# A graph network on one core: 13 of 202 quads of the relation pass made by one-hot products instead of gathered

## What was changed

13 quads (42, 54, ... 186) are gathered neither by GpSimd nor by SyncE. Their rows come about on the core. In the twelve quads before each of them TensorE works on it in parts, right behind its four usual products of a quad: in parts 0 to 7 a product of each of the 25 node blocks, now kept in `nodes`, with a one-hot matrix of 128 x 512 (which picks the source nodes' rows), and in parts 9 and 10 the eight relations, each four products of 128 x 128 of the masked rows with the relation's weight. VectorE makes the 25 one-hot matrices and the 8 masked copies, and writes the result into the ring. SyncE loads the quad's indices, spread over all partitions, between the rows of its own tiles. The turning of the ids at the start of the pass is moved to one set per quad, from one per four quads. The two groups of semaphores for transfers out and in become one.

```diff
-END_AT = SET_AT + 4 * SETS + 4
+END_AT = SET_AT + SETS + 2
+DENSE_STEP = 12
+DENSE_FROM = END_AT + 11
+DENSE = tuple(range(DENSE_FROM + DENSE_STEP, LAST_Q - 2, DENSE_STEP))
+DENSE_TILES = tuple(QUAD * q + j for q in DENSE for j in range(QUAD))
+DENSE_HOTS, DENSE_MASKS = 5, 3
+DENSE_PARTS = tuple(range(-(-NB * i // 8), -(-NB * (i + 1) // 8)) for i in range(8))
+DENSE_REL = {9: range(0, NREL // 2), 10: range(NREL // 2, NREL)}
...
+        dense0 = SPAN * F
+        dense_hot = work[:, dense0:dense0 + DENSE_HOTS * QUAD * P].rearrange("p (r e) -> p r e", e=QUAD * P)
+        dense0 += DENSE_HOTS * QUAD * P
+        dense_mask = work[:, dense0:dense0 + DENSE_MASKS * QUAD * P].rearrange("p (r e) -> p r e", e=QUAD * P)
+        dense0 += DENSE_MASKS * QUAD * P
+        dense_key = work[:, dense0:dense0 + 2 * QUAD * P].rearrange("p (r e) -> p r e", e=QUAD * P).bitcast(I32)
+        dense0 += 2 * QUAD * P
+        dense_src = work[:, dense0:dense0 + QUAD * P]
+        dense_rel = work[:, dense0 + QUAD * P:dense0 + 2 * QUAD * P]
+        dense_row = work[:, dense0 + 2 * QUAD * P:dense0 + 3 * QUAD * P]
...
         def landed(n, q):
 
             k = q % QUADS
             rows = [[min(QUAD, T_REAL - QUAD * r) - sum(t // QUAD == r for t in beside_tiles)
-                     for r in range(k, NQ_FULL, QUADS)] for beside_tiles in (SIDE, SIDE_ATT, SIDE_ATT)]
-            return 16 * (sum(sum(r) for r in rows[:n]) + sum(rows[n][:q // QUADS + 1]))
+                     for r in range(k, NQ_FULL, QUADS)] for beside_tiles in (SIDE + DENSE_TILES, SIDE_ATT, SIDE_ATT)]
+            return sent(k) + 16 * (sum(sum(r) for r in rows[:n]) + sum(rows[n][:q // QUADS + 1]))
...
+            def load_keys(k):
+
+                if k >= 2:
+                    sp.wait_ge(dense_read, k - 1)
+                sp.dma_start(dense_key[:, k % 2, :],
+                             dense_all[k].rearrange("(o e) -> o e", o=1).to_broadcast([P, QUAD * P]))\
+                    .then_inc(dense_in[k % 2], 16)
+
             for i, q in enumerate(ORDER):
+                if i == NQ_FULL // 2:
+                    sp.wait_ge(tiles_set, 1)
+                if 0 <= i - NQ_FULL // 2 < len(DENSE):
+                    k = i - NQ_FULL // 2
+                    with nc.allow_non_contiguous_dma("the indices of four tiles, one after the other"):
+                        sp.dma_start(dense_all[k].rearrange("(j p) -> p j", p=P),
...
+            keys = list(range(len(DENSE)))
             for i, t in enumerate(SIDE):
                 if t // QUAD >= QUADS:
                     sp.wait_ge(agg, at_agg["1"] + QUAD * (t // QUAD + 1) - SPAN)
                 for g in range(0, P, BODY):
+                    if keys and DENSE[keys[0]] - 2 * DENSE_STEP <= t // QUAD - QUADS + 2 * g // BODY:
+                        load_keys(keys.pop(0))
                     _, rows = nc.values_load_multi_w_load_instructions(
                         side_rows[i:i + 1, g:g + BODY], engines=[ENG.SP], min_val=0, max_val=NB * P * NREL - 1,
                         skip_runtime_bounds_check_because="the indices point to rows of the table")
                     for j in range(BODY):
                         sp.dma_start(row_ring[g + j:g + j + 1, t % SPAN, :], rel_table[bass.ds(rows[j], 1), :])\
                             .then_inc(side_in[i % 4], 16)
+
+            for k in keys:
+                load_keys(k)
...
-                    if t not in SIDE:
+                    if t not in SIDE and q not in DENSE:
                         nc.gpsimd.indirect_dma_start(
                             row_ring[:, t % SPAN, :], None, rel_table,
-                            bass.IndirectOffsetOnAxis(ap=idx_b[:, t:t + 1], axis=0)).then_inc(quad_in[q % QUADS], 16)
...
-                    held["rows"] = part_rows(1, i, REL_PARTS[i], lambda b: H[:, b, :])
+                    held["rows"] = part_rows(1, i, REL_PARTS[i], lambda b: nodes[:, b, :])
...
+            def dense_part(k, s):
+
+                if not 0 <= k < len(DENSE):
+                    return
+                if s == 0:
+                    pe.wait_ge(ends_copied, 5)
+                    pe.wait_ge(dense_set, k)
+                for b in DENSE_PARTS[s] if s < len(DENSE_PARTS) else ():
+                    n = k * NB + b
+                    pe.wait_ge(hot_rdy, n + 1)
+                    nc.tensor.matmul(spare_bank, nodes[:, b, :], dense_hot[:, n % DENSE_HOTS, :],
+                                     start=(b == 0), stop=(b == NB - 1)).then_inc(hot_used, 1)
+                for r in DENSE_REL.get(s, ()):
+                    n = k * NREL + r
+                    if r == 0:
+                        pe.wait_ge(row_rdy, k + 1)
+                        nc.tensor.matmul(spare_bank, nil[:, 0:P], rep(nil[:, 0:P], QUAD), start=True, stop=False)
+                    pe.wait_ge(mask_rdy, n + 1)
+                    for j in range(QUAD):
+                        ins = nc.tensor.matmul(spare_bank[:, j * P:(j + 1) * P],
+                                               dense_mask[:, n % DENSE_MASKS, j * P:(j + 1) * P], w_rel[:, r, :],
+                                               start=False, stop=False)
+                    if r == NREL - 1:
+                        ins = nc.tensor.matmul(spare_bank, nil[:, 0:P], rep(nil[:, 0:P], QUAD), start=False, stop=True)
+                    ins.then_inc(mask_used, 1)
+
             pe.wait_ge(h_out, 2 * NB)
             pe.wait_ge(h_out_act, NB)
             zero_blocks(True)
             for q in range(NQ_FULL):
                 if q % QUAD == 0:
                     blocks = blocks_of(ENG.PE, 0, QUAD * q, BODY)
-                    if 0 <= q - SET_AT < 4 * SETS:
-                        turn_ids((q - SET_AT) // 4)
-                    if 0 <= q - END_AT < 20:
-                        spread_ends((q - END_AT) // 4)
+                if 0 <= q - SET_AT < SETS:
+                    turn_ids(q - SET_AT)
+                if 0 <= q - END_AT < 10 and (q - END_AT) % 2 == 0:
+                    spread_ends((q - END_AT) // 2)
                 pe.wait_ge(oh_rdy, at_oh["1"] + q + 1)
-                pe.wait_ge(quad_in[q % QUADS], landed(0, q))
+                if q in DENSE:
+                    pe.wait_ge(dense_set, DENSE.index(q) + 1)
+                else:
+                    pe.wait_ge(quad_dma[q % QUADS], landed(0, q))
                 for i, t in enumerate(SIDE):
                     if t // QUAD == q:
                         pe.wait_ge(side_in[i % 4], 16 * P * (i // 4 + 1))
@@ -1392,6 +1475,7 @@
                                            rel_oh[:, q % REL_BUFS, j, :], row_ring[:, (QUAD * q + j) % SPAN, :],
                                            start=False, stop=False)
                 ins.then_inc(agg, QUAD)
+                dense_part(*divmod(q - DENSE_FROM, DENSE_STEP))
...
+            def dense_quad(k):
+
+                q, at = DENSE[k], QUAD * (DENSE[k] % QUADS)
+                dve.wait_ge(dense_in[k % 2], 16 * (k // 2 + 1))
+                tmp = [dense_mask[:, i, :].bitcast(I32) for i in range(2)]
+                V.tensor_scalar(tmp[0], dense_key[:, k % 2, :], 3, None, ALU.arith_shift_right)
+                V.tensor_scalar(tmp[1], dense_key[:, k % 2, :], NREL - 1, None, ALU.bitwise_and).then_inc(dense_read, 1)
+                drain()
+                V.tensor_copy(dense_src, tmp[0])
+                V.tensor_copy(dense_rel, tmp[1])
+                drain()
+                for b in range(NB):
+                    n = k * NB + b
+                    if n >= DENSE_HOTS:
+                        dve.wait_ge(hot_used, n - DENSE_HOTS + 1)
+                    V.tensor_scalar(dense_hot[:, n % DENSE_HOTS, :], dense_src, thr[:, b:b + 1], node_no[:, 0:1],
+                                    ALU.subtract, ALU.is_equal).then_inc(hot_rdy, 1)
+                dve.wait_ge(hot_used, (k + 1) * NB)
+                V.tensor_copy(dense_row, spare_bank).then_inc(row_rdy, 1)
+                drain()
+                for r in range(NREL):
+                    n = k * NREL + r
+                    if n >= DENSE_MASKS:
+                        dve.wait_ge(mask_used, n - DENSE_MASKS + 1)
+                    V.scalar_tensor_tensor(dense_mask[:, n % DENSE_MASKS, :], dense_rel, float(r), dense_row,
+                                           ALU.is_equal, ALU.mult).then_inc(mask_rdy, 1)
+                dve.wait_ge(mask_used, (k + 1) * NREL)
+                dve.wait_ge(agg, at_agg["1"] + QUAD * (q + 1) - SPAN)
+                V.tensor_copy(row_ring[:, at:at + QUAD, :], spare_bank.rearrange("p (j c) -> p j c", c=P))\
+                    .then_inc(dense_set, 1)
+            for i in range(TABS):
+                dve.wait_ge(tab_out[i], 16 * tab_at[1][i])
+            for k in range(len(DENSE)):
+                dense_quad(k)
```

More of the change, by code:

```diff
@@ L114 @@
 assert BODY * HEADS == P and CHUNKS == 3
+assert not set(SIDE) & set(DENSE_TILES) and DENSE_STEP > max(DENSE_REL)
+assert SPAN * F + (DENSE_HOTS + DENSE_MASKS + 2 + 2 + 1) * QUAD * P <= T * REC
```

(52 more changed lines are left out.)

## The program it belongs to

```python
edge_index = jnp.stack([src, dst])
h = jnp.maximum(_layernorm(x, axis=-1), 0.0)
x = x + _L0_gnn_ref(h, L0_gnn_weight, L0_gnn_bias, ..., edge_weight, src, dst)
h = jnp.maximum(_layernorm(x, axis=-1), 0.0)
x = x + _L1_gnn_ref(h, L1_gnn_weight, src, dst, edge_type_8)
h = jnp.maximum(_layernorm(x, axis=-1), 0.0)
x = x + _L2_gnn_ref(h, edge_index, L2_gnn_att)
h = jnp.maximum(_layernorm(x, axis=-1), 0.0)
x = x + _L3_gnn_ref(h, edge_index, edge_attr_32, ...)

def _L1_gnn_ref(h, weight, src, dst, rel):
    hw = jnp.einsum('ni,rio->nro', h, weight)
    msg = hw[src, rel]
    return jax.ops.segment_sum(msg, dst, num_segments=h.shape[0])
```

## Baseline

| | before |
|---|---|
| time, median of 3 runs | 4614.77 us |
| the profiled execution's span | 4605.0 us |
| GpSimd busy | 3189.0 us (69%) |
| TensorE busy | 2941.2 us (64%) |
| VectorE busy | 2123.5 us (46%) |
| ScalarE busy | 1501.2 us (33%) |
| chain that ended last, largest parts | GpSimd 32%, issue 11%, TensorE 2% |
| the relation pass's gathers (L803), x793 | from 1456.1 to 2454.7 us, 758.1 us busy |

### Profiler output for the unedited kernel

One profiled execution on the slowest core, in us unless ns is written; L12 is line 12 of the kernel. 1 busy time (PEld: TensorE's weight loads), 2 busy tenths in 40 slices (PEclk: granted clock), 3 DMA queues, 4 the chain that ended last, 5 costly groups with the idle time before them and its releaser, 6 DMA issues. The chain is left out here.

```text
span 4605.0 us, 71613 instructions
## 1 busy us (share of the span) xinstructions
PE 2941.2 (64%) x16123; PEld 2544.2 (55%) x16123; DVE 2123.5 (46%) x5357; ACT 1501.2 (33%) x3920; POOL 3189.0 (69%) x3265
## 2 busy tenths in 40 slices
PE   5765555544946334344335898898886777777777
PEld 5765544444943333333334787787674666566665
DVE  8853333323633000000003555555556777777777
ACT  3231111110005333333334444444443344444442
POOL 1657777777832777777776777777773777777774
PEclk7577677766977555555555666666767788888788
DMA  3563333336943222222223444444442555555553
GB/s 99 189 159 134 128 127 134 120 126 219 337 134 133 54 53 54 52 54 54 54 54 99 108 112 113 110 115 109 116 109 80 158 160 160 164 158 163 157 163 92
DMA packets 272714, 565.71 MB, mean 123 GB/s; under 512 B 74992, under 2 KB 94473, under 8 KB 271372
## 3 DMA queue, kind: packets, MB, share of 16 engines
q0 software_dynamic: 118272, 277.27, 22.4%
q1 hardware_dynamic: 143954, 270.69, 17.8%
q10 hardware_dynamic: 10090, 13.23, 1.0%
HBM read 410.30 MB, written 149.98 MB: 122 GB/s over the span
## 5 line engine op out<-in xcount | busy, mean ns | idle before, releaser
L803 POOL DMA_INDIRECT work<-rel_table,idx_b x793 | 758.1, 956 | 376.2 <-issue 371.7
L787 POOL DMA_INDIRECT msgs<-work,idx_a x806 | 816.1, 1013 | 286.2 <-issue 240.2
L818 POOL DMA_INDIRECT work<-kv_table,idx_a x795 | 763.2, 960 | 279.6 <-issue 277.7
L818 POOL DMA_INDIRECT work<-gat_table,idx_a x795 | 756.9, 952 | 260.7 <-issue 260.3
L1391 PE MATMUL banks<-work,arena 128*128 128x128 f32 x1616 | 382.6, 417 | 601.1 <-DMA work<-rel_table,idx_b 456.8
L894 ACT ACTIVATE arena<-iota,dst_local 128x128 f32<-128x128 f32 x1616 | 513.9, 389 | 562.7 <-PE banks L1140 549.2
L1391 PEld LDWEIGHTS banks<-work,arena 128*128 128x128 f32 x1616 | 335.9, 310 | 653.2 <-issue 653.2
L1153 PE MATMUL banks<-work,arena 128*128 128x136 f32 x3232 | 651.6, 364 | 33.4 <-DVE work L1551 28.5
L1153 PEld LDWEIGHTS banks<-work,arena 128*128 128x128 f32 x3232 | 587.5, 263 | 98.6 <-issue 82.5
L1019 ACT ACTIVATE arena<-iota,dst_local 128x128 f32<-128x128 f32 x808 | 257.2, 389 | 541.5 <-PE banks L1391 541.5
L1140 PE MATMUL banks<-nil 128*128 128x272 bf16 x1616 | 418.1, 351 | 0.0
(11 more groups left out here) (327 smaller groups left out, 4667.6 us busy)
## 6 DMA issues: line engine op xcount, KB each, us to landing
work<-msgs SPq DMA_DIRECT2D x105, 516.0 KB, 6.2
attr<-turned_all SPq DMA_DIRECT2D x204, 256.0 KB
turned_all<-work SPq DMA_DIRECT2D x202, 256.0 KB, 3.8
w_rel<-turned_all SPq DMA_DIRECT2D x200, 256.0 KB
work<-rel_table SPq DMA_DIRECT2D x1664, 0.5 KB
bn<-gat_table SPq DMA_DIRECT2D x1408, 0.5 KB
bn<-kv_table SPq DMA_DIRECT2D x1408, 1.0 KB
msgs<-work,idx_a POOLq DMA_INDIRECT x806, 2.5
```

Of the source, the lines that this page charges most:

```text
L787: nc.gpsimd.indirect_dma_start(msgs_all, bass.IndirectOffsetOnAxis(ap=idx_a[:, t:t + 1], axis=0), msg_ring[:, t % SPAN, :], None).then_inc ...
L803: nc.gpsimd.indirect_dma_start(row_ring[:, t % SPAN, :], None, rel_table, bass.IndirectOffsetOnAxis(ap=idx_b[:, t:t + 1], axis=0)).then_in ...
L818: nc.gpsimd.indirect_dma_start(ring[:, t % SPAN, :], None, table, bass.IndirectOffsetOnAxis(ap=idx_a[:, t:t + 1], axis=0)).then_inc(quad_i ...
```

## Expected

The prediction took GpSimd's gathers and SyncE's tile loop to bound the relation pass almost equally. Its terms, 70 + 15 - 28 = 57 us slower, gave 4670 us, range 4605 to 4750.

## Measured

Change in run time: +0.38%.

The changed kernel took 4631.71 us (median of 5 runs, 4627.56 to 4638.35) against 4614.77 us (median of 5 runs) for the kernel before: ratio 1.0038, 95% interval 1.0027 to 1.0049, so it is slower by 17 us. The profiled execution took 4625.8 us against 4605.0 us.

The account below looks back on a forecast made before the run.

Parts of the forecast that it names:

- two loops: Relation pass: GpSimd's gathers, 74 us for 15 quads, and SyncE's tiles, 73 us, bound it almost equally.
- GpSimd's saving of 65 us: Relation pass: the change removes 52 gathers of 1.26 us from GpSimd, 65 us, but leaves SyncE its 13 tiles.
- TensorE's part of the loop: Four quads that SyncE's loop holds: new products make 15.5 us of 8.3, 7 us more in 10 turns, 70 us.
- the low clock after each stand: TensorE behind each stand in the relation pass: with SyncE's loads of indices, some 15 us more.
- a mean clock of 0.75: TensorE in SyncE's loop: three parts of a dense quad take 10 us at 0.7 to 0.8, the share 15.5 us.
- TensorE would catch up at the end: End of the relation pass: 14 quads in the ring done in some 30 us for 58, giving back 28 us.
- VectorE is nearly idle: Relation pass: VectorE is nearly idle here; no us were added for its new work.
- The strongest way to the other side: Relation pass: SyncE's loop doesn't hold TensorE, full clock, 65 us saved but for some 10, 4560 us; faster given 0.15.

## Afterwards

### Why the forecast had the right cause and the wrong size

The main cause of the measured outcome, 4631.7 us against 4614.8 us: taking 52 gathers from GpSimd moved the pass onto another loop that was already as long, and TensorE's new products (for the dense quads, the 13 that are made on the core) made that loop longer. SyncE fetches 13 tiles of the pass row by row, 64 us each, and may start the next only when TensorE has done four more quads. The change puts TensorE's new products between those quads, so SyncE's wait grew from 10.1 to 13.3 us in the mean, and the loop of 15 quads from 73 to 77 us (to 78.5 us in the mean of eight turns with products in each), while the gathers need only some 70 us for it (54 of 1.29 us). With the products left out SyncE's wait was 9.8 us and the kernel took 4577 us beside 4600 us for the one before. With the products kept whole, but 10 dense quads in place of 13 and placed so that none fell into those quads, it was 9.1 us and the kernel took 4568 us beside 4604 us.

Point by point:

- That two loops, GpSimd's gathers (74 us for 15 quads) and SyncE's tiles (73 us), bounded the pass almost equally before the change: right. With two more gathers and two fewer tiles for SyncE the kernel before became slower, by 0.14%; with 11 more gathers by 0.26%.
- That GpSimd's saving of 65 us (52 gathers) would not be seen, since SyncE keeps its 13 tiles: right. TensorE's stands for SyncE's tiles rose from 142 to 285 us, and GpSimd waited 51 us for the ring instead of 5 us.
- That TensorE's part of the loop would grow by 7 us in each of 10 turns, 70 us, and that 15 us more would come from the low clock after each stand and from SyncE's loads of indices: this is the term that was mis-sized, and the step that failed. SyncE's 12 waits in all were 159.5 us for 121.0 us (one of them 18.1 us before the change, the other eleven 9.4 us in the mean), 38 us more, or 3.8 us in each of the 10 turns instead of 7, and this holds the low clock behind each stand already. Its own work rose from 63.3 to 64.0 us a tile, 8 us in 13. Together 47 us were measured for 85 us forecast; SyncE's last transfer went from 2401.0 to 2450.7 us, and 3 us of that is a later start of the pass.
- The reason of the wrong size is the clock; this is worked out from rows, and no run held the clock. The forecast priced four quads and three parts of the new work (one comes behind each quad) at a mean clock of 0.75, 15.5 us, from the busy attention passes. The stretch had 0.84 to 0.85. After a stand of 24 us the first quad ran at 1.2 GHz (2.07 us) and the three products behind it between the levels (4.07 us); those that follow ran at 2.4 GHz, with 1.05 us for a quad and 2.74 us for three products of 512 columns. The whole, from the first quad to SyncE's release, took 13.8 us there, of which some 2.3 us are the slow start. In the Trainium skill, page "TensorE: Matmul & The Clock Gate", Part 1 (The HAM clock gate), the gate gives the array one of two levels, 1.2 or 2.4 GHz; the rows agree, 2.07 and 1.05 us are the same eight records at either. So a mean of 0.75 says what share of a stretch was at which level, and isn't a price for products: here all from the second quad on ran at 2.4 GHz.
- That TensorE would catch up at the end on the quads that then lie in the ring and give back 28 us: right. SyncE's last transfer was 49.7 us later, TensorE's last product 20.2 us, so 29.5 us came back. With the term above at its measured size the sum is 47 - 29 = 18 us, where 17 us were measured and 57 us forecast.
- That VectorE is nearly idle, so that its new work had no term in the sum: right for its own time, incomplete for GpSimd's. Its 33 main operations for a dense quad lengthened the gathers of the pass from 0.956 to 0.990 us in the mean. In the changed kernel this should cost next to nothing, since the gathers don't set the pass there; no run took it away in that kernel. It matters as soon as SyncE's loop is out of the way: there it takes about 25 of 65 us. With SyncE's tiles one in 96 and all of VectorE's new operations cut to 16 columns a gather fell back from 0.983 to 0.944 us and the kernel took 4547.7 us instead of 4571.5 us.
- The strongest way to the other side, SyncE's loop not holding TensorE, with a clock at full speed and 4560 us, had the clock nearly right and its consequence wrong: the clock rose to 0.85, and SyncE's loop held the pass all the same. The time of 4560 us is about what came once the loop was taken out (4565 to 4576 us).

### What to carry to other kernels

Work taken from the engine that sets a stage is only worth the distance to the next loop. Find that loop in the waits before the change: here TensorE stood 142 us for SyncE's tiles, and SyncE 121 us for TensorE, a closed circle with 1 us of room in 74. New work belongs where no one waits for its engine: the same products cost the pass 46 us with SyncE's 13 tiles and 4 us with two such tiles. And a narrower product is no absent product: with 16 columns in place of 512 and 128 TensorE was busy for as long, with the weights still loaded and the clock at 0.55 instead of 0.85.

### What the runs showed of the hardware

- GpSimd's indirect gathers and VectorE's operations on SBUF hold each other up. A gather of 128 rows of 512 B took 0.944 us with VectorE idle and 0.983 us in the mean beside the operations for the dense quads (in the changed kernel with two tiles fetched by SyncE in place of 13, from 1900 to 2050 us). With the 25 one-hot operations (one SBUF tensor in, 0.55 us each) cut to 16 columns it was 0.959 us, with all of VectorE's new operations cut 0.944 us. The 8 masked copies (two SBUF tensors in, 0.69 us each) make most of what the one-hot operations leave.
- Beside a masked copy the hold is all or nothing. With two tiles fetched by SyncE, from 1650 to 2380 us, every gather that started over 0.05 us into a masked copy with over 0.15 us of it left (34 of 34) ended 0.81 to 0.82 us behind the end of that copy, so it grew by what was left of the copy less some 0.13 us, up to 0.48 us. A gather that started in the last 0.12 us of a masked copy, or in the first 0.04 us, was not longer; in the second case the copy was, 0.72 to 0.76 us instead of 0.69 us. In the Trainium skill, page "SBUF — State Buffer", section "Who interferes with whom", the shared port pair of VectorE and GpSimd is an exclusive lock, and an operation with two SBUF inputs contends with GpSimd's reads and not with its writes. The rows agree with a lock held to the end of the operation. That a gather reads its indices on this pair is a possible reason why the masked copies hold it, and wasn't tried.
- TensorE's clock was back at 2.4 GHz from the second quad on after a stand of 24 us, when each quad was followed by products (1.05 us a quad, after 2.07 us for the first). In the kernel before, with four products in 2.07 us every 5 us, it was granted 0.52 to 0.54 from 1700 to 2300 us. The granted clock with the 16-column products was 0.55, though TensorE was as busy by its records (201.6 of 300 us) as with the whole products at 0.85 (200.0 of 300 us): busy time alone doesn't tell which clock is granted.
